# DLRM tower, one core: another order of the work in VectorE's and ScalarE's queues

## The chip, the cores and the metric

One core of a Trainium2 chip. The metric is the device time of one execution in microseconds (us); less is better. Five engines run side by side, each with its own program in order: TensorE (PE; PEld is its load of weights), VectorE (DVE), ScalarE (ACT), GpSimd (POOL) and SyncE (SP), which issues most transfers. They meet in semaphores.

## The reference

39 embedding rows of 16 numbers are gathered for each of 1024 samples. Two layers multiply fields in pairs and contract them with weights, then a small tower follows. All is float32.

```python
e = stack([tbl_f[ids[:, f]] for f in range(39)], axis=1)        # 1024 x 39 x 16
z0 = einsum('bid,bjd->bdij', e, e)                              # all pairs of fields
cur0 = relu(einsum('bdk,kl->bld', z0, W0))                      # 128 maps
next_h, direct0 = split(cur0, 2, axis=1)
z1 = einsum('bid,bjd->bdij', e, next_h)                         # 39 x 64 products
cur1 = relu(einsum('bdk,kl->bld', z1, W1))                      # 128 maps
z = sum(concatenate([direct0, cur1], axis=1), axis=-1)          # over the 16 numbers
h = relu(concatenate([z, dense_ctx]) @ W_top1 + b_top1)
h = relu(h @ W_top2 + b_top2)
y = h @ W_top3
```

## The kernel before

**Tiles and events.** The 1024 samples are 8 blocks of 128; a block is cut into 4 tiles, each with 4 of the 16 numbers (512 columns: 4 numbers x 128 samples). plan() writes one list of events for the whole program: a head of 9, 62 for a block, a tail. Every engine walks the same list with its own leads and lags: at step e an engine handles event e + lead or e - lag, in the order in which its slots_of names the kinds. Blocks 1 to 5 run in a hardware loop. This list and the order of the lines inside each slots_of are the whole schedule; nothing else decides what stands ahead of what.

**Kinds.** The string of a tile, TILE_EVENTS, is F V R 0 F 0 V 0 F H T V F F F (the first three tiles of all have FIRST_EVENTS, with F for V).

- T: TensorE transposes the rows of the tile after next into PSUM (fill, L800). ScalarE copies them out twice (copy_out, L662 and L666), SP stores the second copy in DRAM (L427) and VectorE makes the rounding rest of the first (split_x, L541).
- 0 and R: layer 0 of the next tile, on squares of sums of two fields. TensorE adds the pairs into a PSUM slot (fill, L807). ScalarE squares that twice: into zh, rounded to a short float (L673), and in place (L674). VectorE subtracts the two: the low half zl (low0, L559; for R low_rest, L565). TensorE multiplies zh with the weights' high and low part at its own event (high0, L834), and zl three events later (low0, L841); R has rest0 (L850).
- F: layer 1 of the tile at hand, in full float32. SP spreads a row of the stored copy over the partitions (L421), VectorE multiplies it with the hidden maps (multiply, L551: the "product"), TensorE contracts it (native, L825).
- V: the same product, but split. ScalarE rounds it (round_high, L679), GpSimd makes the low half (L474), TensorE has high1 (L866) and two events later low1 (L873). H is half F, half split (L684, L482, L857, L858).
- M, N, Y: the tower of the block before; M and N are one event in a block each. Its fills are L782 (M) and L790 (N).

TensorE fills a PSUM slot three events ahead. There are two slots, for all of T, R, 0, M, N and Y in turn: a fill waits until the slot's user before the last one has been read, which for a 0 is VectorE's low half.

relu0 (ScalarE, three events after a tile's last 0) gives the hidden maps to the products of the next tile; relu1 (L702) follows a tile's last layer-1 event. GpSimd gathers the rows of the block to come, one event after another (L466), 39 in a block; lay_out (VectorE, L533 to L536, event 33 of a block) waits for all of them and puts them in order for the transposes. Sums over the 16 numbers (L580, L588) are VectorE's too, at set places in tiles 2, 3 and 0.

**Leads.** MULT_LEAD is 4, ACT_LEAD (squares, copy_out, tower) 2, ROUND_LEAD 3, LOW_LEAD 1. So at step e VectorE first takes the low half of event e + 1, if that is a 0, and then the product of event e + 4; ScalarE takes the rounding of event e + 3 and then the square of event e + 2.

Of the kernel before, what the change touches and what calls it, by code (L numbers as in the profile page):

```python
# [22 lines left out]
TILES = BLOCKS * QUARTERS  # L23
# [35 lines left out]
TILE_EVENTS = "FVR0F0V0FHTVFFF"  # L59
FIRST_EVENTS = "FFR0F0F0FHTFFFF"  # L60
FIRST_TILES = 3
TOWER_AT = {1: (12, "M"), 2: (8, "N")}
AHEAD = {"F": 0, "H": 0, "V": 0, "W": 0, "0": 1, "R": 1, "T": 2}
LAYER0, LAYER1, SPLIT1, WHOLE, TOWER = "0R", "FHVW", "HVW", "0HVW", "MNY"
HEAD_EVENTS = [("T", 0), ("R", 0), ("0", 0), ("0", 0), ("T", 1), ("0", 0)] + [("-", None)] * 3
TAIL_EVENTS = [("-", None)] * 6 + [(k, BLOCKS - 1) for k in TOWER]

RING = 4
# [7 lines left out]
MULT_LEAD = 4  # L76
ACT_LEAD = 2
ROUND_LEAD = 3
LOW_LEAD = 1
LOWP_LEAD = 2  # L80
LAG0 = 3
# [21 lines left out]
def with_tower(tiles):  # L103
    found = []
    for q, events in enumerate(tiles):
        kinds = list(events)
        if q in TOWER_AT:
            at, kind = TOWER_AT[q]
            kinds.insert(at, kind)
# [4 lines left out]
def block_events():  # L114

    return with_tower([TILE_EVENTS] * QUARTERS)
# [7 lines left out]
def plan():  # L124
    events, done = [], {}

    def add(kind, at):
        if kind in AHEAD and at >= TILES:
            return
        if kind in TOWER and at < 0:  # L130
            kind = "-"
        layer = layer_of(kind)
        if kind in "HR":
            events.append((kind, at, HALF - 1 if kind == "H" else FULL0))
            return
        n = done.get((layer, at), 0)
        done[layer, at] = n + 1
        events.append((kind, at, PAIR * n))

    for kind, tile in HEAD_EVENTS:  # L140
        add(kind, tile)
# [55 lines left out]
def build(nc, ids, tables, sel_in, fold_in, w0a_in, w0b_in, w1_in, dense_in, top1_in, b1_in, top2_in, b2_in,  # L197
          top3_in, eye_in, out):
    events = plan()
    n_ev = len(events)  # L200
    head = len(HEAD_EVENTS)
    per_block = sum(map(len, block_events()))
# [16 lines left out]
    def through(name, e, i):  # L219
        return upto[name][e] + i * a_block[name]  # L220

    first, last, split_of = {}, {}, {}
# [7 lines left out]
    def opens(e):  # L230
        return first[layer_of(events[e][0]), events[e][1]] == e
# [4 lines left out]
    def prod(e):  # L236
        return (upto["steps1"][e] - 1) % NPROD

    def half(e):
        return (upto["splits"][e] - 1) % NSPLIT  # L240

    def lo(e):
        return (upto["whole"][e] - 1) % NLOW

    def slot_of(e):
        return slot[(upto["slots"][e] - 1) % SLOTS]

    def user_before(e, name, back):

        n = upto[name][e] - back  # L250
        return None if n < 1 else upto[name].index(n)

    with ExitStack() as ctx:
# [107 lines left out]
        def wait_split(engine, e, i):  # L361

            if events[e][0] in LAYER0:
                engine.wait_ge(split0_done, through("splits0", e, i))
            else:
                engine.wait_ge(split1_done, through("splits1", e, i))
# [16 lines left out]
        def kind_of(e):  # L383
            return events[e][0] if 0 <= e < n_ev else None
# [19 lines left out]
        def place_of(e):  # L404
            return (e - head) // per_block, (e - head) % per_block
# [116 lines left out]
        def _(dve):  # L522
# [21 lines left out]
            def multiply(e, i):  # L544
                _, tile, _ = events[e]
                if opens(e):
                    dve.wait_ge(hid_ready, tile + 1 + i * QUARTERS)
                uses = sum(k in LAYER1 and prod(x) == prod(e) for x, (k, _, _) in enumerate(events[:e + 1]))
                dve.wait_ge(spread[prod(e)], 48 * uses + i * (48 * a_block["steps1"] // NPROD))
                to = products[:, prod(e), :].rearrange("p (a b) -> p a b", a=PAIR)  # L550
                dve.tensor_tensor(to, to, hid[:, tile % 2:tile % 2 + 1, :].to_broadcast([P, PAIR, COLS]),  # L551
                                  ALU.mult).then_inc(multiplied, 1)

            def low0(e, i):
                was = user_before(e, "whole", NLOW)
                if was is not None:
                    wait_split(dve, was, i)
                dve.wait_ge(squared, through("steps0", e, i))
                dve.tensor_tensor(zl[:, lo(e), :], slot_of(e).rearrange("p a b -> p (a b)"),  # L559
                                  zh[:, half(e), :].bitcast(F32), ALU.subtract).then_inc(low_v, 1)  # L560

            def low_rest(e, i):
                dve.wait_ge(squared, through("steps0", e, i))
                to = zh[REST_AT[2]:ROWS_R, half(e), 0:COLS]
                dve.tensor_tensor(to, slot_of(e)[REST_AT[2]:ROWS_R, 0, :], to.bitcast(F32),  # L565
                                  ALU.subtract).then_inc(low_v, 1)

            def low1(e, i):
                was = user_before(e, "whole", NLOW)
                if was is not None:  # L570
                    wait_split(dve, was, i)
                dve.wait_ge(rounded, through("rounds", e, i))
                dve.tensor_tensor(zl[:, lo(e), :], products[:, prod(e), :], zh[:, half(e), :].bitcast(F32),
                                  ALU.subtract).then_inc(low_v, 1)
# [15 lines left out]

            def slots_of(e, i):
                b, at = place_of(e)
                if kind_of(e + LOW_LEAD) == "0":
                    low0(e + LOW_LEAD, i)
                if kind_of(e + LOW_LEAD) == "R":
                    low_rest(e + LOW_LEAD, i)
                if kind_of(e + LOW_LEAD) == "W":
                    low1(e + LOW_LEAD, i)
                if kind_of(e + MULT_LEAD) in tuple(LAYER1):
                    multiply(e + MULT_LEAD, i)  # L600
                if kind_of(e + LOW_LEAD) == "T":
                    split_x(e + LOW_LEAD, i)
                if e >= head and at == LAY_OUT_AT and b + 1 < BLOCKS:
                    lay_out(b + 1, i)
                sums(e, i)
# [50 lines left out]
        def _(act):  # L656
            def copy_out(e, i):
                tile = events[e][1]
                act.wait_ge(filled, through("fills", e, i))
                if tile >= XSEL:  # L660
                    act.wait_ge(filled, through("fills", last["0", tile - XSEL], i))
                act.copy(xsel[0:FPAD, tile % XSEL, :], slot_of(e)[0:FPAD, 0, :])  # L662
                if tile >= XRING:
                    n = (tile - XRING) // RING + 1
                    act.wait_ge(x_stored[(tile - XRING) % RING], 16 * n + i * 16)
                act.copy(xrows[:, tile % XRING, :], slot_of(e)[0:FPAD, 0, :]).then_inc(copied, 1)  # L666
# [9 lines left out]
            def round_high(e, i):  # L676
                act.wait_ge(multiplied, through("steps1", e, i))
                wait_halves(act, e, i)
                act.copy(zh[:, half(e), :], products[:, prod(e), :]).then_inc(rounded, 1)  # L679

            def round_last(e, i):
                act.wait_ge(multiplied, through("steps1", e, i))
                wait_halves(act, e, i)
                act.copy(zh[:, half(e), 0:COLS], products[:, prod(e), COLS:WIDE]).then_inc(rounded, 1)  # L684
# [12 lines left out]
            def relu1(tile, i):  # L697
                wait_split(act, split_of[tile], i)
                act.wait_ge(native_done, through("native", last["1", tile], i))
                if tile >= QUARTERS and tile % QUARTERS == 0:  # L700
                    act.wait_ge(cur_feats, tile // QUARTERS + i)
                act.activation(dims_of(1, tile), acc[tile % 2], ACT.Relu).then_inc(cur_ready, 1)  # L702
# [23 lines left out]
            def slots_of(e, i):  # L726
                for tile in range(TILES):
                    if last["0", tile] + RELU_LAG == e:
                        relu0(tile, i)
                    if last["1", tile] + 1 == e:  # L730
                        relu1(tile, i)
                if kind_of(e + ROUND_LEAD) == "H":
                    round_last(e + ROUND_LEAD, i)
                if kind_of(e + ROUND_LEAD) in ("V", "W"):
                    round_high(e + ROUND_LEAD, i)
                if kind_of(e + ACT_LEAD) in ("M", "N", "Y"):
                    tower(e + ACT_LEAD, i)
                if kind_of(e + ACT_LEAD) in tuple(LAYER0):
                    square(e + ACT_LEAD, i)
                if kind_of(e + ACT_LEAD) == "T":  # L740
                    copy_out(e + ACT_LEAD, i)

            act.wait_ge(sel_loaded, 32)
            act.activation(warm[:], eye[:, 0:1], ACT.Square)
# [209 lines left out]
```

## Time and profile before

| | us |
|---|---|
| runs | 893.72, 900.3, 900.41 |
| median | 900.3 |
| profiled execution | 894.5 |
| its span, first to last instruction | 892.6 |
| PE busy | 773.6 (87%) |
| DVE busy | 608.2 (68%) |
| POOL busy | 545.2 (61%) |
| ACT busy | 445.9 (50%) |

The span is the profiler's record of one execution; the time of an execution lies 1.9 us above it. Busy is the union of an engine's instructions, without the issue of transfers and without waits; matmuls overlap, and their ends are modelled.

### The profile page before, as it was taken

How to read it: one execution, taken by the hardware profiler on the slowest of the kernel's cores; microseconds unless marked ns; L12 is line 12 of the kernel's file. 1: busy time of each engine (PE TensorE's matmuls, PEld its weight loads, DVE VectorE, ACT ScalarE, POOL GpSimd, SP SyncE). 2: the span in 40 equal slices, each digit the busy share in tenths (PEclk: the TensorE clock that was granted, in tenths of full speed). 3: DMA queues.
4: the chain of work that ended last, by engine and by line, in shares of the span. 5: the costliest groups of instructions: out<-in, count | busy, mean ns of one | idle time of the engine just before them, and what ended most of it. 6: DMA issues, size and time to landing. Idle time of an engine off the chain costs nothing.

```text
span 892.6 us, 9786 instructions
## 1 busy us (share of the span) xinstructions
PE 773.6 (87%) x2720; PEld 474.6 (53%) x2720; DVE 608.2 (68%) x571; ACT 445.9 (50%) x626; POOL 545.2 (61%) x435
## 2 busy tenths in 40 slices
PE   1038998999899999999899998999899998999897
PEld 1015554556555556556555565555555556555564
DVE  3027658777687668876677668876678767776593
ACT  0035443555546555556455554565554655555631
POOL 6761755775677756677477765787576772333331
PEclk9999999999999999999999999999999999999989
DMA  6029996788698976897877886789967887888780
GB/s 186 7 58 243 242 244 166 184 232 210 182 243 215 241 193 178 206 233 212 219 206 223 222 205 170 212 226 233 231 178 210 228 209 177 220 240 238 195 212 23
DMA packets 70927, 177.43 MB, mean 199 GB/s; under 512 B 22542, under 2 KB 27918, under 8 KB 70775
## 3 DMA queue, kind: packets, MB, share of 16 engines
q1 hardware_dynamic: 60919, 174.57, 73.0%
q0 software_dynamic: 9984, 2.58, 3.3%
q8 instruction: 11, 0.18, 0.1%
q14 instruction: 13, 0.11, 0.0%
HBM read 174.43 MB, written 2.63 MB: 198 GB/s over the span
## 4 chain that ended last, share of the span: by engine, by line
PE 56%; issue 11%; DVE 11%; ACT 9%; POOL 9%; DMA 2%; ACTq 0%; DVEq 0%; POOLq 0%
PE psum L825 30%; POOL rows L466 8%; DVE products L551 6%; PE psum L866 6%; PE psum L834 5%; ACT psum L674 4%; DVE zl L559 4%; ACT zh L673 4%; PE psum L841 3%; PE psum L807 3%; PE psum L873 3%; PE psum L790 2%; DMA rows<-tbl_dram,ids_now 2%; PE psum L782 2%; PE psum L800 1%
## 5 line engine op out<-in xcount | busy, mean ns | idle before, releaser
L825 PE MATMUL psum<-products,w 128*128 128x512 f32 x868 | 399.5, 592 | 3.9 <-DVE products L551 3.9
L551 DVE TENSOR_TENSOR products<-products,psum 128x1024 f32<-128x1024 f32 x320 | 375.9, 1214 | 15.6 <-DMA products<-x_dram 11.1
L466 POOL DMA_INDIRECT rows<-tbl_dram,ids_now x312 | 297.8, 954 | 101.8 <-issue 81.3
L474 POOL TENSOR_TENSOR zl<-products,zh 128x1024 fp32r<-128x1024 f32 x87 | 206.6, 2374 | 136.9 <-ACT zh L679 133.8
L825 PEld LDWEIGHTS psum<-products,w 128*128 128x128 f32 x868 | 163.3, 189 | 155.1 <-issue 133.6
L559 DVE TENSOR_TENSOR zl<-psum,zh 128x1024 fp32r<-128x1024 f32 x96 | 117.2, 1221 | 119.8 <-ACT psum L674 119.7
L679 ACT CAST zh<-products 128x1024 fp32r<-128x1024 f32 x87 | 91.1, 1047 | 197.8 <-DVE products L551 197.8
L673 ACT ACTIVATE zh<-psum 128x1024 fp32r<-128x1024 f32 (+1 forms) x128 | 116.7, 912 | 33.0 <-PE psum L807 32.9
L674 ACT ACTIVATE psum<-psum 128x1024 f32<-128x1024 f32 (+1 forms) x128 | 116.1, 907 | 0.8
L807 PE MATMUL psum<-xsel,sel 104*128 104x512 f32 (+1 forms) x224 | 111.6, 569 | 3.1 <-DVE xsel L541 1.9
L834 PE MATMUL psum<-zh,w0h 128*128 128x512 f32 x192 | 80.3, 418 | 36.2 <-ACT zh L673 36.2
L482 POOL TENSOR_TENSOR zl<-products,zh 128x512 fp32r<-128x512 f32 x32 | 40.8, 1276 | 89.7 <-ACT zh L684 89.6
L834 PE MATMUL psum<-zh,w0l 128*128 128x512 f32 x192 | 76.1, 397 | 0.0
L866 PE MATMUL psum<-zh,w1h 128*128 128x512 f32 x174 | 70.6, 406 | 6.0 <-ACT zh L679 6.0
L841 PE MATMUL psum<-zl,w0h 128*128 128x512 f32 x192 | 72.1, 458 | 1.2 <-DVE zl L559 1.2
L565 DVE TENSOR_TENSOR zh<-psum,zh 12x512 fp32r<-12x512 f32 x32 | 22.1, 689 | 73.0 <-ACT psum L674 73.0
L866 PE MATMUL psum<-zh,w1l 128*128 128x512 f32 x174 | 68.8, 395 | 0.0
L834 PEld LDWEIGHTS psum<-zh,w0h 128*128 128x128 f32 x192 | 36.7, 191 | 55.8 <-ACT zh L673 48.0
L807 PEld LDWEIGHTS psum<-xsel,sel 104*128 104x128 f32 (+1 forms) x224 | 41.9, 188 | 44.7 <-issue 37.6
L873 PE MATMUL psum<-zl,w1h 128*128 128x512 f32 x174 | 63.0, 443 | 2.0 <-POOL zl L474 2.0
L800 PE MATMUL psum<-eye,rows_kept 128*40 128x128 f32 (+1 forms) x128 | 20.1, 281 | 44.8 <-DVE rows_kept L536 44.1
L684 ACT CAST zh<-products 128x512 fp32r<-128x512 f32 x32 | 19.8, 619 | 60.4 <-DVE products L551 60.4
(60 smaller groups left out, 572.3 us busy)
## 6 DMA issues: line engine op xcount, KB each, us to landing
products<-x_dram SPq DMA_DIRECT2D x320, 256.0 KB, 5.1
products<-x_dram SPq DMA_DIRECT2D x640, 128.0 KB, 5.4
rows<-tbl_dram,ids_now POOLq DMA_INDIRECT x312
x_dram<-xrows SPq DMA_DIRECT2D x32, 80.0 KB
w<-w_dram SPq DMA_DIRECT2D x1, 1280.0 KB, 9.3
top<-top_dram SPq DMA_DIRECT2D x2, 512.0 KB, 10.4
products<-w0a_dram SPq DMA_DIRECT2D x1, 448.0 KB, 3.6
products<-w0b_dram SPq DMA_DIRECT2D x1, 448.0 KB, 4.1
```

The lines of the kernel that those rows point to most:

```text
L466: pool.indirect_dma_start(rows[:, f * DIM:(f + 1) * DIM], None, tables[f], bass.IndirectOffsetOnAxis(ap=ids_now[:, f:f + 1], axis=0)).then ...
L474: pool.tensor_tensor(zl[:, lo(e), :], products[:, prod(e), :], zh[:, half(e), :].bitcast(F32), ALU.subtract).then_inc(low_p, 1)
L551: dve.tensor_tensor(to, to, hid[:, tile % 2:tile % 2 + 1, :].to_broadcast([P, PAIR, COLS]), ALU.mult).then_inc(multiplied, 1)
L559: dve.tensor_tensor(zl[:, lo(e), :], slot_of(e).rearrange("p a b -> p (a b)"), zh[:, half(e), :].bitcast(F32), ALU.subtract).then_inc(low_ ...
L673: act.activation(zh[0:r, half(e), 0:n * COLS], src, ACT.Square).then_inc(high0_ready, 1)
L674: act.activation(src, src, ACT.Square).then_inc(squared, 1)
L679: act.copy(zh[:, half(e), :], products[:, prod(e), :]).then_inc(rounded, 1)
L807: ins = pe.matmul(to[0:r, n, :], sel[:, c + n, 0:r], xsel[:, tile % XSEL, :], start=True, stop=True)
L825: ins = pe.matmul(acc[tile % 2], w1[:, c + n, :], products[:, prod(e), n * COLS:(n + 1) * COLS], start=(opens(e) and n == 0), stop=(closes ...
L834: pe.matmul(acc[tile % 2], w[:, c + n, :], zh[:, half(e), n * COLS:(n + 1) * COLS], start=False, stop=False)
L841: ins = pe.matmul(acc[tile % 2], w0h[:, c + n, :], zl[:, lo(e), n * COLS:(n + 1) * COLS], start=False, stop=(closes(e) and n == PAIR - 1))
L866: pe.matmul(acc[tile % 2], w[:, split_chunks.index(c), n, :], zh[:, half(e), n * COLS:(n + 1) * COLS], start=False, stop=False)
```

## The change

Four things, all of them order; no instruction is added or taken away.

- VectorE: at each step the product of event e + 4 now comes ahead of the low half of a 0, and that low half is taken at its own event (LOW0_LEAD = 0), one step later than before.
- ScalarE: within a step the tower, the squares and copy_out come ahead of the roundings; relu1 comes last.
- N goes from place 8 to place 13 in tile 2 of a block.
- The head of the list has its last 0 ahead of the second T.

```diff
-TOWER_AT = {1: (12, "M"), 2: (8, "N")}
+TOWER_AT = {1: (12, "M"), 2: (13, "N")}
-HEAD_EVENTS = [("T", 0), ("R", 0), ("0", 0), ("0", 0), ("T", 1), ("0", 0)] + [("-", None)] * 3
+HEAD_EVENTS = [("T", 0), ("R", 0), ("0", 0), ("0", 0), ("0", 0), ("T", 1)] + [("-", None)] * 3
+LOW0_LEAD = 0
...
             def slots_of(e, i):
                 b, at = place_of(e)
-                if kind_of(e + LOW_LEAD) == "0":
-                    low0(e + LOW_LEAD, i)
                 if kind_of(e + LOW_LEAD) == "R":
                     low_rest(e + LOW_LEAD, i)
                 if kind_of(e + LOW_LEAD) == "W":
                     low1(e + LOW_LEAD, i)
                 if kind_of(e + MULT_LEAD) in tuple(LAYER1):
                     multiply(e + MULT_LEAD, i)
+                if kind_of(e + LOW0_LEAD) == "0":
+                    low0(e + LOW0_LEAD, i)
                 if kind_of(e + LOW_LEAD) == "T":
                     split_x(e + LOW_LEAD, i)
...
                 for tile in range(TILES):
                     if last["0", tile] + RELU_LAG == e:
                         relu0(tile, i)
-                    if last["1", tile] + 1 == e:
-                        relu1(tile, i)
-                if kind_of(e + ROUND_LEAD) == "H":
-                    round_last(e + ROUND_LEAD, i)
-                if kind_of(e + ROUND_LEAD) in ("V", "W"):
-                    round_high(e + ROUND_LEAD, i)
                 if kind_of(e + ACT_LEAD) in ("M", "N", "Y"):
                     tower(e + ACT_LEAD, i)
                 if kind_of(e + ACT_LEAD) in tuple(LAYER0):
                     square(e + ACT_LEAD, i)
                 if kind_of(e + ACT_LEAD) == "T":
                     copy_out(e + ACT_LEAD, i)
+                if kind_of(e + ROUND_LEAD) == "H":
+                    round_last(e + ROUND_LEAD, i)
+                if kind_of(e + ROUND_LEAD) in ("V", "W"):
+                    round_high(e + ROUND_LEAD, i)
+                for tile in range(TILES):
+                    if last["1", tile] + 1 == e:
+                        relu1(tile, i)
```

## Rows read from the trace of the kernel before

**Rows 1.** Windows: busy time (count) of each engine, granted clock, DMA share, GB/s.

```profile
386.00:488.00 102.00, 94.78 (x340) 58.78 (x340) 75.00 (x69) 56.50 (x80) 70.53 (x56) 1.00 0.81 215
...
847.00:854.00 7.00, 6.15 (x23) 5.57 (x24) 6.91 (x6) 2.56 (x5) 0.55 (x2) 0.51 1.05 241
```

**Rows 2.** Waits, whole run: who waited for whom, us in total, times, longest.

```profile
PE psum L834 <- ACT zh L673: 36.2, 27, 1.4
...
DVE products L551 <- DMA products<-x_dram: 11.1, 24, 1.5
...
PE psum L790 <- DVE zl L559: 6.7, 7, 1.1
PE psum L866 <- ACT zh L679: 6.0, 7, 0.9
```

**Rows 3.** Timeline of tile 1 of a block: start, us, instruction, idle before it.

```profile
405.12 0.63 PE L807 MATMUL psum<-xsel,sel 104*128 104x512 f32 x2
405.17 1.02 ACT L674 ACTIVATE psum<-psum 128x1024 f32<-128x1024 f32 x1
...
406.22 1.22 DVE L559 TENSOR_TENSOR zl<-psum,zh 128x1024 fp32r<-128x1024 f32 x1 [2.01 <-ACT psum L674]
...
407.36 1.21 DVE L551 TENSOR_TENSOR products<-products,psum 128x1024 f32<-128x1024 f32 x1
...
408.68 1.05 ACT L679 CAST zh<-products 128x1024 fp32r<-128x1024 f32 x1 [2.49 <-DVE products L551]
...
409.63 1.02 ACT L673 ACTIVATE zh<-psum 128x1024 fp32r<-128x1024 f32 x1
...
410.70 0.50 PE L834 MATMUL psum<-zh,w0h 128*128 128x512 f32 x1 [1.38 <-ACT zh L673]
```

**Rows 4.** Timeline of TensorE's loads of weights in the same tile.

```profile
408.69 0.19 PEld L807 LDWEIGHTS psum<-xsel,sel 104*128 104x128 f32 x1 [0.24 <-issue]
...
410.81 0.19 PEld L834 LDWEIGHTS psum<-zh,w0l 128*128 128x128 f32 x1
411.04 0.19 PEld L834 LDWEIGHTS psum<-zh,w0h 128*128 128x128 f32 x1
...
411.97 0.19 PEld L866 LDWEIGHTS psum<-zh,w1h 128*128 128x128 f32 x1
...
413.78 0.54 PEld L800 LDWEIGHTS psum<-eye,rows_kept 128*80 128x80 f32 x4
```

**Rows 5.** Timeline of TensorE: the same stall in tiles 0, 2 and 0.

```profile
386.83 0.50 PE L834 MATMUL psum<-zh,w0h 128*128 128x512 f32 x1 [1.38 <-ACT zh L673]
...
437.07 0.50 PE L834 MATMUL psum<-zh,w0h 128*128 128x512 f32 x1 [1.38 <-ACT zh L673]
...
488.88 0.50 PE L834 MATMUL psum<-zh,w0h 128*128 128x512 f32 x1 [1.38 <-ACT zh L673]
```

**Rows 6.** Groups by line, 386 to 488 us: busy us, mean ns, idle before.

```profile
L466 POOL DMA_INDIRECT rows<-tbl_dram,ids_now x39 | 37.0, 949 | 9.7 <-issue 8.2
...
L580 DVE TENSOR_REDUCE maps<-maps 128x64 f32<-128x768 f32 x2 | 3.0, 1494 | 0.0
```

**Rows 7.** Timeline: lay_out in block 0, last gather and lay_out in a steady block.

```profile
131.79 0.18 DVE L533 COPY ids_now<-ids_all 128x39 int32<-128x39 int32 x1 [4.30 <-DMA rows<-tbl_dram,ids_now]
...
426.01 0.94 POOL L466 DMA_INDIRECT rows<-tbl_dram,ids_now  x1 [0.30 <-issue]
...
434.86 0.18 DVE L533 COPY ids_now<-ids_all 128x39 int32 x1
...
435.02 0.72 DVE L536 COPY rows_kept<-rows 128x624 f32<-128x624 f32 x1
```

**Rows 8.** Chain of work that ended last: the two gathers in it, start and us.

```profile
124.02 7.74 DMA rows<-tbl_dram,ids_now
...
530.04 6.12 DMA rows<-tbl_dram,ids_now
```

## The prediction

> **What bounds the kernel now.** I read the windows first: in a steady stretch of 102 us TensorE is busy 94.8 us, more than any other engine, so what can be won there is its 7.2 us of idle time and what hangs on it [rows 1]. The list of waits says where that time lies: three waits that come back in every block [rows 2]. L834 (high0) waits for ScalarE's square 27 times, 36.2 us; L790 (the fill of N) waits for VectorE's low half 7 times, 6.7 us; L866 (high1) waits for ScalarE's rounding 7 times, 6.0 us. Then I took the timeline of one tile, tile 1 of its block, and numbered its events from 0: F V R 0 F 0 V 0 F H T V M F F F. The reader should see the knot in it [rows 3]: VectorE is idle for 2.01 us until the square of event 3 is there, takes that low half at 406.22, and only then the product of event 6 at 407.36. ScalarE, idle 2.49 us for that product, rounds it at 408.68, and only then squares event 5 (409.63), although PSUM had been filled for it since 405.75 (405.12 + 0.63). TensorE stands until 410.70. In both queues, which run in order, the step that is needed later stands first.
>
> One such stall costs more than its 1.38 us. Loads of weights come 0.23 us apart when nothing is in the way (410.81, 411.04), so after the load at 408.69 the next two would have come at 408.92 and 409.15; the second came at 410.81 [rows 4]. The loss is 1.66 us: 0.28 us of restart on top of the gap. Four of these stalls, 386.83 to 488.88, enclose a block of 102.05 us; the plain tile between the first two lasts 23.87 us, 22.2 without the stall [rows 3, 5].
>
> **ScalarE: squares before roundings.** At event 3 of its program the square of event 5 now goes first. The in-place square of event 3 began at 405.17 and lasts 1.02 us, so the copy of event 5 runs from 406.2 to 407.2 and its square in place to 408.2. TensorE asks for the copy at 408.92: the stall goes, with 1.7 us to spare. Gain: 27 x 1.66 = 44.8 us. The rounding of event 6 (1.05 us) now stands behind both squares and ends at 409.2. high1 of event 6 loaded at 411.97 [rows 4], 410.31 without the stall, so 1.1 us are left; GpSimd's subtraction behind that rounding starts 0.5 us earlier than before.
>
> The copy of the transposed tile (copy_out) also passes a rounding, so the store on SP's queue, and the spreads queued behind that store, start earlier by at least that rounding's 1.05 us, except in the tile of M, where load_dense waits for M's fill anyway. I cost this at nothing: it gives the transfers more time. relu1 goes last in its event, behind the two squares of R: at most 2 x 1.02 us later. Its reader, R's matmul two events on, comes about 3 us into the tile; nothing is lost as long as squares and relu1 together stay under that. The square of R itself comes earlier by the length of relu1.
>
> **VectorE: products before low halves.** The product of event 6 moves into the 2.01 us of idle time, 404.2 to 405.4, so the low half of event 3 stays at 406.22. Then come the products of events 8 and 9, and only then the low half of event 5. At 1.14 us per step (406.22 to 407.36) these start at 407.4, 408.5 and 409.6; the low half ends at 410.85. Who waits for it first is the fill of T, which reuses its PSUM slot: loaded at 413.78 [rows 4], 412.12 without the stall. Cover: 1.27 us. In two tiles of a block that cover is used up, because a partial sum (1.49 us, [rows 6]) stands in between: in tile 2 the low half then ends near 412.4, in tile 3, with another sum further ahead, at 412.4 to 412.8. That is 0.3 to 0.7 us late with 0.28 us of restart. I take 0.6 us, for 13 such tiles 8 us; the bounds are 0, if the sums overlap better, and 13 x 1.2 = 16 us, if both come at their full length.
>
> The third wait, high1 in tile 3, came from the product of event 11 queued behind low half and sums; its rounding then queued behind a square. Now the product goes ahead of the low half of event 7. I count this wait as gone: 6.0 + 7 x 0.28 = 8.0 us, between 0 and 8.0.
>
> **N five events later.** Its fill had to wait for the low half of event 5; now it waits for that of event 7, at a point where the low matmuls of event 7 have just waited for the same thing. Gain: 6.7 + 7 x 0.28 = 8.7 us. Its 16 matmuls stay, its activations move behind relu0, ahead of a rounding that has idle time before it. T of that tile now waits for the low half of event 5: counted above.
>
> **lay_out behind one product, ahead of a low half.** lay_out stands at event 33 of a block, event 2 of tile 2, and waits for all 39 gathers. The low half of event 3 used to stand ahead of it and now stands behind it. In the block at hand tile 2 starts 26.37 us after tile 1 [rows 3, 5], at 427.9; lay_out ran at 434.86 [rows 7], 6.9 us in, and will be asked for 3.8 us in, where the low half has about 0.8 us of cover. The last gather is issued 1.9 us before the tile begins (426.01), perhaps 0.5 us earlier after the change, and the chain of waits has gathers that took 6.12 us to land in a later block and 7.74 us in the first [rows 8]: that is 3.7 to 5.3 us in. So lay_out may be held for 0 to 1.5 us. In steady blocks I count nothing; in block 0, where it waited 4.30 us with nothing urgent behind it [rows 7], I take 1.5 us, between 0 and 4.3.
>
> **Head.** The fifth and sixth event change places, since the last low half would otherwise stand behind a product that waits for it. Layer 0 of the first tile is ready as early, the second tile's rows one event later. I take nothing, within 1 us.
>
> **The clock.** From 847 to 854 us the granted clock was 0.51, the 1.2 GHz level, and 1.00 in the steady stretch [rows 1]; just ahead of it TensorE had stood for a high0 and an N within 2 us of each other. 6.15 us of work at half speed give back 3.1 us if the clock stays up, and I take that, since both gaps go. The Trainium skill ("TensorE: Matmul & The Clock Gate", Why this matters for your kernels) has idle gaps between bursts of matmuls bring the clock down, though gaps longer than these two; no row shows the cause. Were it another, the 3.1 us would stay lost: 843.
>
> **Sum.** 44.8 + 8.7 + 8.0 + 3.1 = 64.6 us gained, 8 + 1.5 = 9.5 us given back: 55 us off the profiled execution's own 894.5 us (span 892.6) gives 839.5, so 840. A block would take 102.05 - 9.0 + 1.2 = 94.2 us. The runs before had a median of 900.3 us, 5.8 above the profiled one; one trace can't show what the others had more of, and I predict from the profiled one.
>
> **Why nothing else binds at 94 us.** GpSimd, the nearest, is busy 70.5 of 102 us, and the issue of its gathers adds 8.2 us [rows 1, 6]: 79 of 94. VectorE has 75 of 94, the DMA engines 0.81 x 102 / 94 = 0.88, under the 1.05 that they show at 847 us.
>
> **Rivals.** (1) Gathers land later because spreads are denser. If all take the 7.74 us of block 0, lay_out ends 6.2 us into tile 2, the fill of event 7 is held 0.7 us and T as much again, with restarts 2.0 us, 1.4 over the forecast: 8 us over six blocks, 848. For it: those 7.74 us were measured where spreads were densest. Against: the later 6.12 us. The Trainium skill ("DMA: Bandwidth & Descriptors", Queues, rings and completion order) has each DMA engine take turns between its queues, a packet at a time, which speaks against this change; no row shows the turns.
> (2) Products asked for earlier have not landed, and a low half waits behind each. Now 24 products waited, 1.5 us at most [rows 2]. If that gives back 1 us in each of 28 tiles: 868.
> (3) The stall only moves: T's fill waits as long as high0 did, in every tile. For that the low half of event 5 must end 2.7 us later than worked out, two products more: 894, no change.
> (4) Slower: lay_out holds the low halves behind a late gather. A block has 9.0 us to lose, after 0.8 us of cover from 3.8 us on, so it decides from a gather that lands 13.6 us into the tile, 16 us after its issue, twice the worst row. At 18 us, 2 us a block beyond the gain: 909.
> (5) Nothing is given back: 830.
>
> **Chances.** Forecast (831 to 846) 0.62; rival 1 0.17; rival 2 0.08; rival 3 0.04; rival 4 0.03; rival 5 0.06. The range from 828 to 860 holds forecast, rival 5 and most of rival 1. About 1% is what a measurement of this kernel can tell from no change (its runs spread by 0.7%): faster 0.93, same 0.04, slower 0.03.
>
> **What will show it.** L834's wait for ScalarE should fall from 36 us to under 3, those of L790 and L866 to near 0; new should be L800 waiting for VectorE's low half, twice a block, 0.3 to 0.7 us; a block of 93 to 95 us. Wrong would be: L800 or L807 waiting in every tile (rivals 2, 3), lay_out with idle time behind the gathers in every block (1, 4), or over 10 us of L873 waiting for GpSimd, which would make its chain of gathers and subtractions the bound.

## The result, and the profile after

| | before | after |
|---|---|---|
| median of the runs, us | 897.92 (4 runs) | 841.54 (839.6 to 845.67, 4 runs) |
| ratio, 95% interval | | 0.938 (0.933 to 0.944) |
| profiled execution, its span | 894.5, 892.6 | 841.64, 839.8 |
| PE busy | 773.6 (87%) | 763.0 (91%) |

The change made the kernel 6.2% faster. 840 us was forecast, and the range 828 to 860 holds the result. The sum came out right partly because errors of its terms cancelled: T's wait was put too high, block 0 and the two blocks with a late gather too low. The table behind the experiments has them.

Line numbers after the change: fills are L802 (T), L809 (layer 0), L792 (N); L836 high0, L843 low0, L868 high1, L875 low1, L827 native; on ScalarE L674 and L675 squares, L680 round_high; on VectorE L552 multiply, L560 low0, L534 to L537 lay_out, L581 sums; on GpSimd L467 gathers, L475 its low half. Windows over one steady block and over a stretch of block 0, columns as in [rows 1]:

```profile
331.80:425.40 93.60, 93.43 (x342) 59.04 (x341) 74.79 (x70) 56.98 (x79) 70.89 (x56) 1.00 0.96 224
...
130.00:137.00 7.00, 4.20 (x9) 3.14 (x10) 6.17 (x8) 2.24 (x3) 0.95 (x1) 0.51 0.31 80
```

In the steady block TensorE has 0.17 us left without work by this row, where it had 7.2 us of 102 [rows 1]. The starts of N in two successive blocks give the block's length, 425.38 - 331.76 = 93.62 us:

```profile
331.76 0.38 PE L792 MATMUL psum<-act,top 128*128 128x128 f32 x2
...
425.38 0.38 PE L792 MATMUL psum<-act,top 128*128 128x128 f32 x2
```

That is 8.4 us less than the 102.05 of before [rows 3, 5]. The list of waits has lost its three groups of [rows 2]: no line of it has L836 or L868 waiting for ScalarE or L792 waiting for VectorE. In their place stand:

```profile
PE psum L809 <- DVE zl L560: 8.4, 4, 5.3
PE psum L802 <- DVE zl L560: 2.9, 5, 1.2
PE psum L875 <- POOL zl L475: 2.4, 2, 1.9
```

The timeline of tile 1 of a steady block, against [rows 3]:

```profile
387.54 1.22 DVE L552 TENSOR_TENSOR products<-products,psum 128x1024 f32<-128x1024 f32 x1
...
387.80 1.02 ACT L674 ACTIVATE zh<-psum 128x1024 fp32r<-128x1024 f32 x1 [0.49 <-PE psum L809]
...
389.66 1.01 ACT L674 ACTIVATE zh<-psum 128x1024 fp32r<-128x1024 f32 x1
389.77 1.22 DVE L560 TENSOR_TENSOR zl<-psum,zh 128x1024 fp32r<-128x1024 f32 x1 [1.00 <-ACT psum L675]
...
390.91 2.34 DVE L552 TENSOR_TENSOR products<-products,psum 128x1024 f32<-128x1024 f32 x2
...
391.51 1.03 ACT L680 CAST zh<-products 128x1024 fp32r<-128x1024 f32 x1
...
392.70 0.40 PE L836 MATMUL psum<-zh,w0h 128*128 128x512 f32 x1
...
393.17 1.22 DVE L560 TENSOR_TENSOR zl<-psum,zh 128x1024 fp32r<-128x1024 f32 x1
...
395.67 0.54 PEld L802 LDWEIGHTS psum<-eye,rows_kept 128*80 128x80 f32 x4
```

The knot is undone as worked out. The product of event 6 is made (387.54) before the low half of event 3 (389.77); the square of event 5 (389.66) stands ahead of the rounding of event 6 (391.51); high0 of event 5 starts at 392.70 with no bracket, so without idle time. The low half of event 5 starts 3.40 us after that of event 3 (forecast 3.4) and ends 1.28 us before T's load (forecast 1.27).

**Block 0** is the new weak place. Its timeline:

```profile
130.76 0.18 DVE L534 COPY ids_now<-ids_all 128x39 int32<-128x39 int32 x1 [7.30 <-DMA rows<-tbl_dram,ids_now]
...
131.53 1.22 DVE L560 TENSOR_TENSOR zl<-psum,zh 128x1024 fp32r<-128x1024 f32 x1
...
132.80 1.22 PE L809 MATMUL psum<-xsel,sel 104*128 104x512 f32 x2 [5.28 <-DVE zl L560]
```

VectorE sits 7.30 us in lay_out until the last gather has landed, the low half behind it comes late, and the fill that reuses its slot stands 5.28 us. From 130 to 137 us the granted clock is 0.51, the 1.2 GHz level (window above): it falls 2.5 us into the stall and rises again at 136.9 us. What that costs on top is half of TensorE's work in it and not half of its length, since the stall takes up 2.8 us of it. TensorE works 4.1 us at the lower level, so I estimate 2.0 us.

**A late gather** does the same in two more blocks, on a smaller scale. GpSimd's queue, VectorE's and TensorE's, from three answers:

```profile
492.76 0.96 POOL L467 DMA_INDIRECT rows<-tbl_dram,ids_now  x1 [4.16 <-issue]
...
512.44 0.18 DVE L534 COPY ids_now<-ids_all 128x39 int32 x1 [3.21 <-DMA rows<-tbl_dram,ids_now]
...
514.49 0.73 PE L809 MATMUL psum<-xsel,sel 104*128 104x512 f32 x2 [1.63 <-DVE zl L560]
...
519.64 0.63 PE L802 MATMUL psum<-eye,rows_kept 128*80 128x128 f32 x4 [1.22 <-DVE zl L560]
```

One gather was issued 4.16 us late, lay_out stood 3.21 us, and two fills waited. The other block has a gap of 4.05 us at 217.31, and lay_out stood 3.12 us there. The trace of before has such gaps too (4.64 us at 222.48, 3.54 us at 517.81), but lay_out waited 0.54 us in the one block and for nothing in the other; I take it that the slower block hid them.

### The profile page after: what moved, and what is told of

The parts are those of the page before. It is cut to its first block, busy times and chain, and to the rows that moved or that the text cites. A ratio compares the mean times of both kernels' runs of the same rounds, so it can differ in the third digit from the quotient of the medians.

```text
span 839.8 us, 9791 instructions
## 1 busy us (share of the span) xinstructions
PE 763.0 (91%) x2720; PEld 475.5 (57%) x2720; DVE 607.7 (72%) x571; ACT 448.9 (53%) x626; POOL 546.7 (65%) x435
## 4 chain that ended last, share of the span: by engine, by line
PE 66%; POOL 13%; issue 9%; DVE 7%; DMA 3%; ACT 2%; POOLq 0%; DVEq 0%; ACTq 0%
PE psum L827 34%; POOL rows L467 10%; PE psum L868 7%; PE psum L836 6%; PE psum L809 4%; PE psum L843 4%; PE psum L875 4%; DVE products L552 3%; DMA rows<-tbl_dram,ids_now 3%; DVE zl L560 2%; PE psum L792 2%; POOL zl L475 2%; PE psum L802 2%; PE psum L784 1%; ACT psum L675 1%
## 5 line engine op out<-in xcount | busy, mean ns | idle before, releaser
L552 DVE TENSOR_TENSOR products<-products,psum 128x1024 f32<-128x1024 f32 x320 | 378.5, 1216 | 48.8 <-ACT psum L693 35.1
L827 PE MATMUL psum<-products,w 128*128 128x512 f32 x868 | 398.1, 592 | 2.4 <-DVE products L552 2.4
L467 POOL DMA_INDIRECT rows<-tbl_dram,ids_now x312 | 297.7, 954 | 102.0 <-issue 83.3
L475 POOL TENSOR_TENSOR zl<-products,zh 128x1024 fp32r<-128x1024 f32 x87 | 207.6, 2387 | 141.1 <-ACT zh L680 132.3
L827 PEld LDWEIGHTS psum<-products,w 128*128 128x128 f32 x868 | 164.3, 189 | 156.7 <-issue 135.9
L674 ACT ACTIVATE zh<-psum 128x1024 fp32r<-128x1024 f32 (+1 forms) x128 | 117.4, 917 | 113.9 <-PE psum L809 113.9
L680 ACT CAST zh<-products 128x1024 fp32r<-128x1024 f32 x87 | 90.8, 1043 | 83.3 <-DVE products L552 83.3
L560 DVE TENSOR_TENSOR zl<-psum,zh 128x1024 fp32r<-128x1024 f32 x96 | 117.0, 1219 | 14.1 <-ACT psum L675 13.8
L809 PE MATMUL psum<-xsel,sel 104*128 104x512 f32 (+1 forms) x224 | 111.3, 568 | 11.5 <-DVE zl L560 8.4
L675 ACT ACTIVATE psum<-psum 128x1024 f32<-128x1024 f32 (+1 forms) x128 | 116.2, 908 | 0.8
L836 PE MATMUL psum<-zh,w0h 128*128 128x512 f32 x192 | 78.1, 407 | 0.0
L836 PE MATMUL psum<-zh,w0l 128*128 128x512 f32 x192 | 76.4, 398 | 0.0
L809 PEld LDWEIGHTS psum<-xsel,sel 104*128 104x128 f32 (+1 forms) x224 | 41.7, 189 | 54.6 <-issue 36.2
L843 PE MATMUL psum<-zl,w0h 128*128 128x512 f32 x192 | 69.9, 447 | 0.1
L868 PE MATMUL psum<-zh,w1h 128*128 128x512 f32 x174 | 68.9, 396 | 0.0
L868 PE MATMUL psum<-zh,w1l 128*128 128x512 f32 x174 | 68.2, 392 | 0.0
L875 PE MATMUL psum<-zl,w1h 128*128 128x512 f32 x174 | 64.4, 451 | 2.4 <-POOL zl L475 2.4
L663 ACT CAST xsel<-psum 40x512 fp32r<-40x512 f32 x32 | 18.6, 581 | 85.1 <-PE psum L802 85.1
L802 PE MATMUL psum<-eye,rows_kept 128*40 128x128 f32 (+1 forms) x128 | 20.5, 285 | 46.1 <-DVE rows_kept L537 43.1
L692 ACT ACTIVATE psum<-psum 64x512 f32<-64x512 f32 x32 | 18.1, 567 | 73.2 <-PE psum L843 73.2
```

Source lines behind the costliest of these rows:

```text
L467: pool.indirect_dma_start(rows[:, f * DIM:(f + 1) * DIM], None, tables[f], bass.IndirectOffsetOnAxis(ap=ids_now[:, f:f + 1], axis=0)).then ...
L475: pool.tensor_tensor(zl[:, lo(e), :], products[:, prod(e), :], zh[:, half(e), :].bitcast(F32), ALU.subtract).then_inc(low_p, 1)
L674: act.activation(zh[0:r, half(e), 0:n * COLS], src, ACT.Square).then_inc(high0_ready, 1)
L675: act.activation(src, src, ACT.Square).then_inc(squared, 1)
L809: ins = pe.matmul(to[0:r, n, :], sel[:, c + n, 0:r], xsel[:, tile % XSEL, :], start=True, stop=True)
L827: ins = pe.matmul(acc[tile % 2], w1[:, c + n, :], products[:, prod(e), n * COLS:(n + 1) * COLS], start=(opens(e) and n == 0), stop=(closes ...
```

## The experiments

Three questions: which of the two new orders takes the stall away, what N's place is worth by itself, and what lay_out's place costs. My theory was that ScalarE's order frees high0 and VectorE's mostly prepares what comes after; the rivals stand in the expectations. All ratios are against the kernel before.

| kernel | median, us | ratio, 95% interval |
|---|---|---|
| act_only | 847.70 | 0.944 (0.940 to 0.949) |
| dve_n | 842.30 | 0.939 (0.934 to 0.943) |
| act_n | 846.34 | 0.941 (0.937 to 0.944) |
| squares | 841.03 | 0.939 (0.936 to 0.942) |
| n_only | 893.44 | 0.994 (0.992 to 0.997) |
| no_n | 852.64 | 0.949 (0.944 to 0.954) |
| gat_after | 871.42 | 0.972 (0.969 to 0.976) |
| gat_before | 918.18 | 1.022 (1.018 to 1.027) |
| sums | 837.51 | 0.935 (0.932 to 0.938) |
| lay36 | 837.82 | 0.932 (0.928 to 0.935) |
| lay34_sums | 831.14 | 0.924 (0.921 to 0.928) |
| lay36_sums | 829.63 | 0.923 (0.919 to 0.926) |

**act_only: ScalarE's order alone.** The kernel before with only ScalarE's part of the change (tower, copy_out and relu1 move with the squares, as there).

```diff
+                if kind_of(e + ACT_LEAD) in tuple(LAYER0):
+                    square(e + ACT_LEAD, i)
...
                 if kind_of(e + ROUND_LEAD) in ("V", "W"):
                     round_high(e + ROUND_LEAD, i)
...
-                if kind_of(e + ACT_LEAD) in tuple(LAYER0):
-                    square(e + ACT_LEAD, i)
```

> ScalarE's order alone; VectorE, head and N as before. Theory A (the knot has two strands, and cutting either frees high0): the square of event 5 no longer waits for a product that VectorE makes late, so L834's wait for ScalarE falls from 36 us to under 3; the waits of N (L790) and of high1 in tile 3 (L866) stay at about 1 us a block each. 898 - 45 = 853 us. Rival (both queues must be turned, since the late product still holds ScalarE or TensorE somewhere else): 885 us or more, with the stall showing at L866 or L834 in each tile.

Measured 847.70. The wait for the square is gone without any help from VectorE. The time is 5 us under theory A because N's wait fell as well, from 6.7 to 1.5 us. Its list of waits still has high1 and N (line numbers of TensorE's program are one higher here than before):

```profile
PE psum L867 <- ACT zh L679: 6.2, 8, 0.8
...
PE psum L791 <- DVE zl L559: 1.5, 5, 0.3
```

**dve_n: the change without ScalarE's order.** VectorE's order, the head and N as changed; ScalarE as before.

```diff
-                if kind_of(e + ACT_LEAD) in tuple(LAYER0):
-                    square(e + ACT_LEAD, i)
...
                 if kind_of(e + ROUND_LEAD) in ("V", "W"):
                     round_high(e + ROUND_LEAD, i)
...
+                if kind_of(e + ACT_LEAD) in tuple(LAYER0):
+                    square(e + ACT_LEAD, i)
```

> VectorE's order, head and N as in the changed kernel; ScalarE's order as before. Theory A: the product of event 6 comes 3 us earlier, the rounding of it fits between the squares of events 3 and 5, and the square of event 5 is ready 0.7 us before TensorE asks: L834's wait under 3 us, 842 to 846 us, so ScalarE's half adds next to nothing to VectorE's. Rival (ScalarE's order is what frees high0): 842 + 45 = 887 us, L834 waiting 36 us.

Measured 842.30, the same as the whole change and inside theory A. No high0 or high1 of its list waits for ScalarE. So either order by itself undoes the knot: the square came late because the rounding ahead of it waited for a product. Make the product earlier, and the rounding is done in time; put the square ahead of the rounding, and it no longer matters. n_only below, in which high0 keeps its wait, shows that N's move, which dve_n has too, is not what did it. The 44.8 us that I booked to ScalarE's order belong to whichever comes first.

**squares: two of ScalarE's moves undone.** In the changed kernel relu1 goes first again and copy_out last.

```diff
+                    if last["1", tile] + 1 == e:
+                        relu1(tile, i)
...
-                if kind_of(e + ACT_LEAD) == "T":
-                    copy_out(e + ACT_LEAD, i)
...
-                for tile in range(TILES):
-                    if last["1", tile] + 1 == e:
-                        relu1(tile, i)
+                if kind_of(e + ACT_LEAD) == "T":
+                    copy_out(e + ACT_LEAD, i)
```

> The changed kernel with relu1 first in its event and copy_out behind the roundings, as before the change; squares still ahead of roundings. My theory: both moves are worth nothing, 841 to 845 us; SP's store starts later, DMA waits of L552 rise by a few us off the path. Rival (the earlier store is part of the gain): 850 us or more, with L552 waiting for x_dram over 30 us.

Measured 841.03: these two moves are worth nothing here, as costed. The products' waits for spreads rose from 11.3 to 19.6 us, off the path, as expected.

**act_n: ScalarE's order and N, without VectorE's order.**

```diff
-LOW0_LEAD = 0
+                if kind_of(e + LOW_LEAD) == "0":
+                    low0(e + LOW_LEAD, i)
...
-                if kind_of(e + LOW0_LEAD) == "0":
-                    low0(e + LOW0_LEAD, i)
```

> Kernel before with ScalarE's new order and N at place 13; VectorE's order and the head as before. With ScalarE's order alone (847.7 us) two waits were left in every block: N's fill 1.5 us in 5 waits and high1 in tile 3 5.8 us in 7. Theory A: VectorE's order is needed for high1 in tile 3 alone, so N's wait goes and high1's stays: 7 x (0.83 + 0.28) = 7.8 us over the changed kernel's waits, less the 2.9 us that T's fill waits there and less block 0's longer stall (1.5 us before, 5.3 after, with the clock's fall behind it): 841.5 + 7.8 - 2.9 - 3.8 = about 843, range 840 to 847. Rival: VectorE's order does more than the waits show; then 852 or more. Second rival: VectorE's order only costs; then under 839.

Measured 846.34, at the upper end of theory A; its interval overlaps that of the change, so the time alone does not settle it. The profile does: the span from one lay_out to the next is 94.82 us, against 93.61 in the changed kernel, and high1 keeps its wait:

```profile
PE psum L867 <- ACT zh L679: 6.1, 13, 0.9
```

On the other side lay_out, which has a low half fewer behind it, costs less in block 0: TensorE's idle time between 120 and 145 us comes to 3.5 us, against 5.3 in the changed kernel, and the clock does not fall there. So VectorE's order wins some 1.2 us in a steady block and gives part of it back in block 0.

**n_only: N at place 13 in the kernel before.**

```diff
-TOWER_AT = {1: (12, "M"), 2: (8, "N")}
+TOWER_AT = {1: (12, "M"), 2: (13, "N")}
```

> N at place 13 alone, all else as before. My theory: only N's wait goes (L790 from 6.7 us to near 0), 898 - 9 = 889 us. Rival (the wait moves to T or to the low matmuls behind it, so nothing is won): 898 us.

Measured 893.44, 5.3 us less, between the two. N's wait is gone, but high1's 6.0 us became 11.1; I take it that the stall at N had given the roundings time, which was not tested:

```profile
PE psum L834 <- ACT zh L673: 34.2, 27, 1.4
PE psum L866 <- ACT zh L679: 11.1, 13, 0.9
```

**no_n: the change with N at place 8.** The same line, the other way round, in the changed kernel.

> The changed kernel with N back at place 8. My theory: N's fill then waits for the low half of event 5, which now stands behind two products and a sum and ends near 412.4 where N asks at 409.8: 2.6 us and 0.28 of restart, in 7 blocks 20 us, less 2 us of T's own wait in that tile: 860 us, L790 waiting 18 us for VectorE. Rival (N's place is worth only the 8.7 us that it cost before): 850 us.

Measured 852.64, some 11 us more than the change: between my number and the rival's. Its trace comes from an execution of 861.6 us, well above the median (852.38 without it), so only the list of waits is used: N's fill waits 11.6 us in 7 waits, longest 2.3, where before it waited 6.7. So N's move is worth 5.3 us beside the old order, 1.4 beside ScalarE's alone (847.70 to 846.34, within what the runs tell) and some 11 in the whole change, where VectorE's order delays the low half that N's fill waits for. The 8.7 us of my sum are no price of N by itself.

**gat_after and gat_before: gathers later.** The gathers of a block are spread over three more events, in both kernels, so that the last ones are issued later and lay_out waits longer.

```diff
-GATHER_END = 30
+GATHER_END = 33
```

> The changed kernel with the last gathers of a block issued some three events later (GATHER_END 33 for 30), nothing else. Theory L (lay_out, first in VectorE's queue, holds the low half of event 3 and with it the fills of events 7 and T): the last gather is issued some 5 us later, lay_out is held some 5 us in each of 7 blocks, and nearly all of it reaches TensorE: 842 + 30 = 872 us or more, L809 waiting 25 us or more for VectorE. Rival (late gathers cost only what the transposes themselves wait for, whatever stands behind lay_out): under 850 us.

> The kernel before with the same later gathers. Theory L: there the low half of event 3 stands ahead of lay_out, and lay_out is asked for 3 us later, so TensorE loses about 1 us a block: 898 + 5 = 903 us. Rival (gathers bind in either order): 925 us or more.

Measured 29.9 us more than the change, and some 21 us more than before. In the changed kernel it is the fill of layer 0 that waits:

```profile
PE psum L809 <- DVE zl L560: 31.3, 8, 6.7
```

That is 22.9 us more than in the change. The clock, which I had not counted, comes on top: it falls six times in this trace, with 24.5 us of TensorE's work at the 1.2 GHz level, where the change has one fall with 4.1 us. By half of the work I estimate that at 10 us, and the two together come to a little more than the 29.9. So the 30 us of theory L came out with a smaller wait than I had put in, and the near hit is partly luck.

In the kernel before the waits grew much less: N's from 6.7 to 12.7 us, low1's from 2.0 to 5.2. Most of the rest is the clock: this trace has eight falls to the 1.2 GHz level, 44 us together, at stalls of 1.0 to 2.7 us. TensorE works some 40 us of them, so I estimate their cost at 20 us, where the kernel before lost 3.1; with the waits that is somewhat more than the 21 us measured. One of the falls, at a 2.70 us wait of low1:

```profile
231.50:238.00 6.50, 5.80 (x11) 3.48 (x11) 0.81 (x1) 2.88 (x3) 2.54 (x3) 0.50 1.05 269
```

So the waits fit the mechanism argued (lay_out holds the low halves in the changed kernel and less urgent work in the one before), but the kernel before lost 21.0 us where theory L had 5, and the two differ by 9 us (29.9 - 21.0) where I had looked for 25. Theory L left out the clock.

**sums: partial sums later.** In the changed kernel the partial sums of tiles 2 and 3 now stand behind the low halves of events 5 and 7; until then one in each of the two tiles stood ahead of that of event 5.

```diff
-DIRECT_PARTS, DIRECT_LAST = [(2, 4), (2, 6)], (3, 1)
-CUR_PARTS, CUR_LAST = [(3, 3), (3, 5)], (0, 2)
+DIRECT_PARTS, DIRECT_LAST = [(2, 9), (2, 10)], (3, 1)
+CUR_PARTS, CUR_LAST = [(3, 9), (3, 10)], (0, 2)
```

> The changed kernel with the four partial sums of a block moved to places 9 and 10 of tiles 2 and 3, behind the low halves of events 5 and 7. My theory: T's wait for the low half (L802) goes and a steady block comes down from 93.6 to about 93.0 us; the blocks with late gathers give 1.4 us more each: 835 us. Rival (sums cost nothing where they are, as T's wait is under 0.2 us in most blocks; or they now hold the products of the next tile): 840 us or more.

Measured 837.51, halfway between my number and the rival's, and its interval overlaps that of the change, so the time alone does not show a gain. The trace does: T's wait for the low half is gone from the list, and a steady block takes 93.11 us (lay_out at 318.57 and 411.68), against 93.61. Block 0's stall is still there (6.3 us).

**lay36, lay34_sums, lay36_sums: lay_out later.** LAY_OUT_AT 36 puts lay_out behind the low halves of events 3 and 5 of its tile, 34 behind that of event 3 alone; GATHER_AT (38 with 36) starts the next gathers behind lay_out. The last two have the sums moved as well.

```diff
-LAY_OUT_AT = 33
-GATHER_AT = 35
+LAY_OUT_AT = 36
+GATHER_AT = 38
```

> Changed kernel with lay_out at event 36 in place of 33 and nothing else moved except the start of the gathers by two events. Theory L: block 0's stall and the clock's fall go (841.5 - 5.6 - 3.4 = 832.5), the short waits of T's fill behind the sums stay, and lay_out's own 0.9 us may add to one of them a block: 830 to 836. Rival: the time stays within 2 us of 841.5.

> As the kernel with lay_out at 36 and the sums moved, but lay_out at event 34: it stands behind the low half of event 3 and ahead of the product of event 9 and the low half of event 5. Theory L: in block 0 the fill of event 7 is free, but the products of events 8 and 9, already due, and the low half of event 5 come 5 us late, so native of event 8 or the fill of T waits some 3 us there: 833, range 829 to 836. If lay_out's place made no difference, 837; if its one step behind the first low half were all, 827.

> Changed kernel with the partial sums two and more steps off the low half of event 5 (as in the kernel that moved the sums alone, 837.5 us) and lay_out at event 36 of a block in place of 33, so that it stands behind the low halves of events 3 and 5 of tile 2; the gathers of the next block start two events later too. Theory L: lay_out behind a late gather holds the low half ahead of a fill of layer 0, 5.3 us in block 0 with 3.4 us of the halved clock behind it, and 2 to 3 us in two more blocks. With nothing urgent behind lay_out these go: 837.5 - 5.6 - 3.4 - 2 = about 827, range 824 to 831. Rival: the transposes of the next block, which read what lay_out writes, now wait for it instead, and the time stays at 835 to 839.

Measured 837.82, 831.14 and 829.63; lay36 is 2 us above its expectation, the others lie inside. With lay_out at 36 and the sums moved, lay_out still waits in block 0, but with the two low halves ahead of it. Its timeline of VectorE in block 0:

```profile
129.25 1.22 DVE L560 TENSOR_TENSOR zl<-psum,zh 128x1024 fp32r<-128x1024 f32 x1
131.71 0.18 DVE L534 COPY ids_now<-ids_all 128x39 int32<-128x39 int32 x1 [1.25 <-DMA rows<-tbl_dram,ids_now]
```

And a window as long as a steady block of this kernel (lay_out at 316.41 and 409.53 us):

```profile
318.57:411.68 93.11, 93.11 (x342) 59.23 (x341) 75.25 (x70) 56.61 (x79) 70.72 (x56) 1.00 0.88 233
```

In block 0 TensorE has no gap near lay_out and the clock stays up there. By the window the steady block is 93.11 us of work in 93.11 us: TensorE alone is the bound. That is no shorter than in sums, so what lay_out's place adds lies in block 0 and in the blocks with a late gather. This kernel beats both, by 7.7% over before, and its interval lies clear of the change's. At 34 the low half of event 5 comes late instead, as theory L had it, and T's fill pays (4.09 us; I had written some 3):

```profile
132.36 0.18 DVE L534 COPY ids_now<-ids_all 128x39 int32<-128x39 int32 x1 [6.04 <-DMA rows<-tbl_dram,ids_now]
...
136.66 1.08 PE L802 MATMUL psum<-eye,rows_kept 128*80 128x128 f32 x4 [4.09 <-DVE zl L560]
```

34 and 36 can't be told apart by their times. In lay36, with the sums in place, the transposes wait for lay_out once a block: 49.1 us in 8 waits, 42.7 of them in the head, where every kernel has such a wait (42.5 to 44.1), so 6.4 us in 7.

```profile
PE psum L802 <- DVE rows_kept L537: 49.1, 8, 42.7
```

That kept it from the 832.5 of its expectation, and so did the 3.4 us that I had put for the clock in block 0, where only 2.0 were to be won; with the sums moved as well no such wait is left.

## Why the prediction came out right, step by step

| term of the sum, us | forecast | in the trace after |
|---|---|---|
| high0's stall gone | +44.8 | +44.8: no wait left |
| N | +8.7 | +8.7: no wait for VectorE left |
| high1 in tile 3 | +8.0 | +8.0: no wait left |
| the clock stays up | +3.1 | +1.1: that fall is gone, but one in block 0 costs 2.0 |
| lay_out in block 0 | -1.5 | -5.6 (5.28 + 0.28), and +3.4 unforeseen |
| T's fill | -8 | -4.3 (2.9 + 5 x 0.28) |
| layer 0's fill in two later blocks | 0 | -2.9 (8.4 - 5.28 - 0.74 of the head, + 2 x 0.28) |
| sum | 55.1 | 53.2 |

The spans differ by 892.6 - 839.8 = 52.8 us. The first three gains are the forecast's prices for waits that are gone from the list. Left out are small terms: a third stall in block 0 of before (0.93 us at 140.93), which is gone as well, and low1's waits (2.0 us before, 2.4 after).

- **The three waits.** Right in mechanism and size. That 0.28 us of restart belongs to each stall holds up: a block lost 4 x 1.66 + 1.23 + 1.14 = 9.0 us of stalls by the forecast's prices, got 0.45 back (0.17 + 0.28) as T's wait, and became 8.4 us shorter. Wrong was the attribution of the 44.8 us to ScalarE's order: dve_n has them all without it.
- **T's fill.** Over-sized. The step "I take 0.6 us, for 13 such tiles" failed: T waits 0.17 us in tile 2 of the steady block shown and not at all in tile 3. Of the 2.9 us in the whole trace, 2.4 stand in the two blocks with a late gather.
- **lay_out.** The step that failed is "where it waited 4.30 us with nothing urgent behind it". The kernel before had already lost time behind it. Its TensorE timeline in block 0, which I had not read there:

```profile
133.84 0.73 PE L841 MATMUL psum<-zl,w0h 128*128 128x512 f32 x2 [1.22 <-DVE zl L559]
...
136.60 1.98 PE L825 MATMUL psum<-products,w 128*128 128x512 f32 x4 [1.59 <-DVE products L551]
```

These two stalls, 1.22 + 1.59 + 2 x 0.28 = 3.4 us, gave way to one of 5.28. The cost itself went beyond my bound of 4.3, because lay_out began to wait 4.0 us earlier (at 123.46 us, where it was 127.49) while the last gather landed only 1.0 us earlier (130.76 against 131.79 us): in block 0 the faster kernel hardly made its gathers land earlier. The net, 2.2 us, is near my 1.5 by luck, and the clock's 2.0 us come on top.
- **The clock.** "Both gaps go" was true of the place at 847 us, and the clock did not fall there. But 2.0 us went again at 130 us, in a stall that the change made longer. Nor were the two gaps shown to be the cause: the kernel before has the same pair in five other blocks, and the clock stays up there (see the last part). The Trainium skill ("TensorE: Matmul & The Clock Gate", Why this matters for your kernels) has idle gaps between bursts of matmuls bring the clock down; the 5.28 us stall, in which the clock fell, agrees, while the falls at stalls of 1.0 to 2.7 us in gat_before come with shorter gaps than that section speaks of.
- **What was costed at nothing** (copy_out, relu1, the head) cost nothing: squares, and the head's own wait of 0.74 us against 0.73 before.
- **Rival 1** came in part: lay_out held the low halves in three blocks. Not because spreads were denser, though: the DMA share rose from 0.81 to 0.96, yet of the six lay_outs after block 0 four waited for nothing, and ahead of the two others GpSimd's issue of gathers had a gap of 4.05 or 4.16 us. In dve_n, squares and sums, too, lay_out waits more than 0.3 us after block 0 only in the two blocks with such a gap. That the gap is the cause is argued from this, not tested.
- **Rivals 2, 3 and 4** did not come: products waited for spreads 11.3 us in all (11.1 before), and no fill waited in every tile. gat_after shows that rival 4's mechanism exists: three events' delay of the last gathers takes back 29.9 of the 56 us, an estimated 10 of them by the clock.

The runs of before had a median some 3 us above the profiled execution, those after lie on it; what the former had more of stays open.

## What to carry to other kernels

When two in-order queues wait for each other, look for the one instruction that stands ahead of a more urgent one: moving it in either queue may be enough, so price the moves together and not one by one. An instruction that waits for a transfer holds all that is queued behind it, and a faster kernel can reach it sooner while the transfer lands hardly earlier (4.0 against 1.0 us in block 0): put it behind what is urgent (lay36_sums won 12 us over the change by that and by moving the partial sums). Read the first block apart from the steady ones, in the kernel before as well.

## What the hardware showed that I had not expected

- TensorE's clock fell to the 1.2 GHz level at stalls that look small: in the kernel before from 847.1 to 854.0 us, at stalls of 1.29 and 1.04 us 2.3 us apart; in gat_before eight times. Half of TensorE's work in a fall is 1.5 to 3.1 us in these two traces; a stall can cost that much more than its own length.
- But the stalls alone do not decide it. In the kernel before the same pair stands 2.2 us apart in five other blocks without a fall, in the last of them with 1.30 us (at 743.69) and 1.05 us. The 16 matmuls behind the second stall show the clock by their length:

```profile
745.93 2.05 PE L790 MATMUL psum<-act,top 128*128 128x128 f32 x16 [1.05 <-DVE zl L559]
...
847.85 3.78 PE L790 MATMUL psum<-act,top 128*128 128x128 f32 x16 [1.04 <-DVE zl L559]
```

And every trace of this case has the same wait of 2.35 us at some 73 us, in the head. In seven of the fourteen the clock falls within 1 us of its end, in the seven others, before and after among them, it stays up. Windows of after and of act_n:

```profile
73.50:77.00 3.50, 3.47 (x9) 1.81 (x10) 3.44 (x4) 1.47 (x3) 0.00 (x0) 1.00 0.96 247
...
73.50:77.00 3.50, 3.50 (x6) 1.62 (x6) 2.56 (x3) 0.17 (x1) 0.00 (x0) 0.55 1.04 239
```

So one fall more or less in a single trace is no sure effect of a change of order.
- GpSimd issues two gathers of every run 2.3 to 6.6 us late with nothing in the profile that it waits for: at 222 and 518 us before, at 217 and 493 after. Counted from the start these are the 114th and the 227th gather in all fourteen traces, 113 apart, whatever the kernel and the time. What it is stays open.
- Gathers take several us to land whatever the kernel: 6.12 and 7.74 us in the chain before [rows 8], 7.23 us in that of after; lay_out waits out what is left of this when its place comes early.
